# Attention-weighted sum in three 64-column matmuls with one sum each, and one transpose of the result

### What does this kernel compute?

```python
q = (x @ Wq).reshape(N, HEADS, DH)           # x is [4096, 128], DH = 64
k = (x @ Wk).reshape(N, HEADS, DH)
v = (x @ Wv).reshape(N, HEADS, DV)
scores = jnp.einsum('nhd,mhd->hnm', q * SCALE, k)
scores = jnp.where(adj[None, :, :] > 0, scores, NEG_INF)   # adj is [4096, 4096]
attn = jax.nn.softmax(scores, axis=-1)
sat = jnp.einsum('hnm,mhd->nhd', attn, v).reshape(N, V_DIM)
out = jnp.concatenate([sat[:SIZE_U] @ weightr, sat[SIZE_U:] @ weightd], axis=0) + bias
x = layernorm(x + leaky_relu(out, 0.01))
```

### What does the change do?

`weigh` before took a high probability block against both parts of the values (128 columns wide, the two parts in separate columns) and a low block against the high part (64 columns). Now the high block is used in two matmuls of 64 columns, and all three products go into the same 64 columns of PSUM. Before, the two 64-column sums of a head were scaled into two summands, and `turn_sat` added them while it turned them, by two matmuls with the identity that accumulate. Now there is one summand and one plain transpose.

```diff
-        summands = sb("summands", [P, 2, HEADS, DH], F32)
+        summands = sb("summands", [P, HEADS, DH], F32)
...
-                nc.scalar.mul(summands[:, :, h, :], ps[:, SAT + h, 0:2 * DH].rearrange("p (s d) -> p s d", d=DH),
-                              inverse[:, par, h:h + 1]).then_inc(scaled, 1)
+                nc.scalar.mul(summands[:, h, :], ps[:, SAT + h, 0:DH], inverse[:, par, h:h + 1]).then_inc(scaled, 1)
...
             def weigh(h, block, hi, lo, start, stop):
-                v = v_split[:, block, h, :, :].rearrange("p s d -> p (s d)")
-                nc.tensor.matmul(ps[:, SAT + h, 0:2 * DH], hi, v, start=start, stop=False, skip_group_check=True)
-                return nc.tensor.matmul(ps[:, SAT + h, 0:DH], lo, v[:, 0:DH], start=False, stop=stop,
+                sat = ps[:, SAT + h, 0:DH]
+                nc.tensor.matmul(sat, hi, v_split[:, block, h, 0, :], start=start, stop=False, skip_group_check=True)
+                nc.tensor.matmul(sat, hi, v_split[:, block, h, 1, :], start=False, stop=False, skip_group_check=True)
+                return nc.tensor.matmul(sat, lo, v_split[:, block, h, 0, :], start=False, stop=stop,
                                         skip_group_check=True)
...
             def turn_sat(tile):
                 pe.wait_ge(scaled, HEADS * (tile + 1))
-                for s in range(2):
-                    last = nc.tensor.matmul(ps[:, SAT + 1, SIDE_T:SIDE_T + P],
-                                            summands[:, s, :, :].rearrange("p h d -> p (h d)"), ident[:, :],
-                                            start=s == 0, stop=s == 1)
-                last.then_inc(sat_turned, 1)
+                nc.tensor.transpose(ps[:, SAT + 1, SIDE_T:SIDE_T + P], summands[:, :, :].rearrange("p h d -> p (h d)"),
+                                    ident[:, :]).then_inc(sat_turned, 1)
```

### What does the profiler show before the change?

One profiled execution on the slowest core, in us unless ns is written; L12 is line 12 of the kernel. 1 busy time (PEld: TensorE's weight loads), 2 busy tenths in 40 slices (PEclk: granted clock), 3 DMA queues, 4 the chain that ended last, 5 costly groups with the idle time before them and its releaser, 6 DMA issues.

```text
span 614.2 us, 15937 instructions
## 1 busy us (share of the span) xinstructions
PE 578.2 (94%) x6530; PEld 437.4 (71%) x6530; DVE 554.7 (90%) x1022; ACT 466.1 (76%) x599; POOL 461.0 (75%) x294
## 2 busy tenths in 40 slices
PE   6886999999999999999999999999999999999973
PEld 4364686777777777777777777777777777777762
DVE  4798999999999999999999999999999999999942
ACT  4555777788787887778787887878787887878771
POOL 1017677888888788988888888888888888888761
PEclk9998999999999999999999999999999999999997
DMA  7899999999999999999999999999999999999762
GB/s 179 193 208 211 173 194 182 188 195 185 183 196 184 203 181 181 186 193 179 197 187 190 186 202 174 194 180 187 177 200 191 197 190 170 200 191 184 140 118 57
DMA packets 285304, 112.18 MB, mean 183 GB/s; under 512 B 266800, under 2 KB 275760, under 8 KB 284720
## 3 DMA queue, kind: packets, MB, share of 16 engines
q1 hardware_dynamic: 276448, 77.61, 72.0%
q0 software_dynamic: 8784, 33.56, 34.0%
HBM read 69.73 MB, written 2.10 MB: 117 GB/s over the span
## 4 chain that ended last, share of the span: by engine, by line
PE 66%; DMA 15%; ACT 10%; issue 5%; SPq 2%; DVE 1%; POOL 0%; POOLq 0%; DVEq 0%
PE ps L665 24%; PE ps L675 17%; PE ps L681 13%; DMA dt_parts<-d_parts 10%; ACT rows L391 9%; PE ps L682 7%; PE ps L708 3%; DMA q_lo<-dt_parts 2%; SPq L262 2%; DMA mask<-in_adj_dram 2%; DMA x_rows<-in_x_dram 1%; PE ps L716 1%; PE ps L717 1%; PE ps L762 1%; ACT p_hi L397 1%
## 5 line engine op out<-in xcount | busy, mean ns | idle before, releaser
L499 DVE CUSTOM_DVE_ANT_0 rows<-ps,mask 128x1024 f32<-128x1024 f32 x256 | 307.0, 1218 | 22.8 <-PE ps L665 12.4
L391 ACT ACTIVATE rows<-rows,shift,exp_scale 128x2048 f32<-128x2048 f32 x128 | 268.6, 2098 | 0.0
L307 POOL TENSOR_TENSOR d_parts<-rows,d_parts 128x2048 f16<-128x2048 f32 x64 | 262.4, 4100 | 1.8
L302 POOL CAST d_parts<-rows 128x2048 f16<-128x2048 f32 x64 | 121.2, 1894 | 104.5 <-ACT rows L391 75.4
L397 ACT CAST p_hi<-ps 128x1024 f16<-128x1024 f32 x128 | 128.3, 1003 | 53.6 <-PE ps L675 53.6
L510 DVE TENSOR_TENSOR p_lo<-ps,p_hi 128x1024 f16<-128x1024 f32 x128 | 156.5, 1223 | 9.3 <-ACT p_hi L397 8.0
L665 PE MATMUL ps<-k_split,q_hi 128*128 128x512 f16 x512 | 152.9, 380 | 5.5 <-DVE maxes L499 5.4
L665 PE MATMUL ps<-k_split,q_lo 128*128 128x512 f16 x512 | 152.5, 380 | 0.0
L675 PEld LDWEIGHTS ps<-ident,rows 128*128 128x128 f32 x1024 | 117.7, 141 | 42.3 <-ACT rows L391 20.5
L675 PE MATMUL ps<-ident,rows 128*128 128x128 f32 x1024 | 135.3, 275 | 8.5 <-ACT rows L391 3.5
L681 PE MATMUL ps<-v_split,p_hi 128*128 128x128 f16 x1024 | 103.9, 220 | 0.8 <-DVE active L525 0.8
(11 more groups left out here) (65 smaller groups left out, 419.2 us busy)
## 6 DMA issues: line engine op xcount, KB each, us to landing
x_cols<-in_adj_dram POOLq DMA_DIRECT2D x58, 512.0 KB, 7.3
mask<-in_adj_dram POOLq DMA_DIRECT2D x3, 1024.0 KB, 9.7
x_rows<-in_x_dram SPq DMA_DIRECT2D x4, 512.0 KB, 6.3
out_dram<-normed SPq DMA_DIRECT2D x32, 64.0 KB, 6.2
q_hi<-dt_parts SPq DMA_DIRECT2D x4, 256.0 KB, 10.6
q_lo<-dt_parts SPq DMA_DIRECT2D x4, 256.0 KB, 12.3
dt_parts<-d_parts SPq DMA_TRANSPOSE x64, 9.0
q_hi<-dt_parts SPq DMA_DIRECT2D x4, 192.0 KB, 5.0
```

Source lines behind the costliest of these rows:

```text
L302: nc.gpsimd.tensor_copy(d_parts[:, h, 0, :], rows[:, h, SEND_COLS]).then_inc(send_hi_ready, 1)
L307: nc.gpsimd.tensor_tensor(d_parts[:, h, 1, :], rows[:, h, SEND_COLS], d_parts[:, h, 0, :], ALU.subtract)\
L391: nc.scalar.activation(rows[:, h, c], rows[:, h, c], ACT.Exp, bias=shift[:, h:h + 1], scale=exp_scale[:, :], accum_out=sums[:, par, h, par ...
L499: nc.vector.tensor_tensor_reduce(out=rows[:, h, c], in0=wide_scores(par), in1=mask[:, tile_par, c], scale=1.0, scalar=2 * MASKED, op0=ALU. ...
```

### What were the times without the change?

| | before |
|---|---|
| median of 3 runs | 620.66 us (618.40 to 623.41) |
| the profiled execution, its time | 616.35 us |
| the profiled execution, its span | 614.2 us |
| PE (TensorE matmul) busy | 578.2 us, 94% |
| DVE (VectorE) busy | 554.7 us, 90% |
| ACT (ScalarE) busy | 466.1 us, 76% |
| POOL (GpSimd) busy | 461.0 us, 75% |
| chain that ended last, by engine | PE 66%, DMA 15%, ACT 10% |
| L708 (`turn_sat`), 128 matmul instructions, PE busy | 22.1 us |
| L681 and L682 (`weigh`), 4096 matmuls, PE busy | 394.1 us |

### What did the forecast say?

TensorE was taken to bound the kernel: 620.7 us less 13 us from `turn_sat`, with `weigh` unchanged, gave 607.7 us; a quarter to a third of the gain was taken off for VectorE and DMA transposes, giving 611 us, range 604 to 628.

### What happened to the run time?

Change in run time: +1.3%.

| | before | after |
|---|---|---|
| median, both measured side by side | 621.44 us (4 runs, 618.40 to 623.41) | 629.35 us (4 runs, 627.71 to 631.41) |
| ratio to before | | 1.0133, 95% interval 1.0080 to 1.0186 |
| the profiled execution, its time and span | 616.35 us, 614.2 us | 631.41 us, 629.2 us |
| PE busy | 578.2 us | 576.7 us |
| TensorE waits on `dt_parts` (DMA transposes) | 4.1 us | 21.2 us |

The kernel became 8 us slower, and TensorE is not busier. The two traced executions lie further apart than the medians, 631.41 against 616.35 us, so 15 us: the trace before is of a quick execution, the one after of the slowest of its four. Medians are over all runs of a kernel and ratios over its fast runs alone, those within 1.5% of its fastest, so that the two can differ by a microsecond.

What follows compares the result with a forecast made beforehand.

Steps and rivals of the forecast that it cites:

- What bounds the kernel: Steady part: TensorE bounds, busy 168.36 of 170 us; VectorE close behind at 96%, DMA engines busy throughout.
- The saving in `turn_sat`: Four f32 instructions, 0.53 us, become one transpose of 0.12 us: 0.41 us a tile saved, 13 us over 32 tiles.
- The three matmuls: In `weigh`, three 64-column matmuls at 28 ns need 84 ns a block against 85 ns: no change.
- The milder danger: In `weigh`, 2 ns more on each of 6144 matmuls adds 12 us; slower by over 1% had chance 0.21.
- The rival I feared: In `weigh`, weight loads pace the stream: 128 ns a block, 88 us more, about 699 us; chance slower by over 1% 0.21.
- The deduction for what lies behind TensorE: A quarter to a third of the gain taken off for VectorE, 98% busy, and DMA transposes: 607.7 becomes 611 us.

### Why was the prediction wrong?

I forecast 611 us, a gain of 10, and the kernel took 629.35 us, 1.3% slower than before.

**The main cause.** The change takes about 7 us of work off TensorE, but TensorE then waits 21.2 us instead of 4.1 us (in the traced executions, 631.41 and 616.35 us) for the half of the probabilities that the DMA engines transpose. With most of the adjacency loads taken off the DMA engines, the change made the kernel 6.6 us faster (607.68 against 614.32 us) and those waits were 3.4 us. So the loss of 8 us is made where the DMA transposes compete with the other DMA traffic, and not by the array work.

**What bounds the kernel** was said to be TensorE, busy 168.36 of 170 us, with VectorE and the DMA transposes somewhere behind. TensorE and VectorE were read rightly: with room on the DMA engines TensorE was 169.35 us busy, VectorE 97%, and the whole saving arrived. The DMA transposes were read too lightly. They are part of a loop: GpSimd splits a head's probabilities, their transpose is issued 6.6 us after the split began, and GpSimd may begin on this head again only when it has landed. The heads alternate, with a transpose every 8.6 us, so split and transpose share 17.2 us and a transpose has 10.6 us to land. It landed after 9.0 us at the median and 11.7 us at most, so the tail had no room already, and the 7.5 us to be saved over 32 tiles would have taken 0.2 us more from it. When each transpose was held back until the one before had landed, it took 10.4 us, one came every 10.4 us, and the kernel before took 728.00 us, with 89% of its chain in DMA.

**The saving in `turn_sat`** was forecast as 0.41 us a tile, 13 us. The trace shows 0.39 us, and the difference of two kernels with light DMA traffic gives 12.6 us. This step held.

**The three matmuls** were forecast at 84 ns a block, no change. They take 87.5 ns against 85 ns, 5 us in all, and 6.0 us when the new `weigh` was timed alone with light traffic. Here the step was mis-sized: 28 ns for a matmul was a rounded reading, and 24 matmuls of 64 columns in a row take 0.70 us, 29.2 ns each. The milder danger that was named, 2 ns more on each of 6144 matmuls and so 12 us, came true in part: 2.5 ns, but only once for each of the 2048 blocks. The Trainium skill, in "TensorE: Matmul & The Clock Gate", section "Wait — 56ns, not 53.3ns?", has a fixed 2.5 ns on each matmul above its columns at 2.4 GHz. An estimate by that figure is 3 x 29.2 = 87.5 ns for three of 64 columns and 85.0 ns for one of 128 with one of 64; this case's traces agree, 87.5 and 85 ns. The rival I feared, a weight load pacing the stream at 42.5 ns a matmul, did not occur.

**The deduction for what lies behind TensorE**, a quarter to a third of the saving, is the step that failed. It was to go to VectorE and to the transposes. VectorE, 97% busy with light DMA traffic, took none that could be seen. The new `turn_sat` alone, with all DMA traffic, gave 4 to 5 us of its 12.5 (616.31 against 620.04 us); waits on the transposes rose from 4.1 to 13.6 us. The new `weigh` alone cost 10 us (631.29 against 620.04 us) where 5 are its own pace, with 15.3 us of those waits. I let the second limit take a part of a gain; the waits on it took all of the gain and 8 us more.

**What stays open** is why the waits rose so far. A second limit alone would make the gain vanish, not turn it round, and it does not explain why the new `weigh`, which makes TensorE slower, waits more. Late landings are part of the mechanism: 6 of 53 transposes landed over 10.5 us before, 14 with either half of the change, 20 with both. With light traffic none did, in the kernel before, with the new `weigh` alone, or with the whole change. Each late one held GpSimd up, and so delayed the next of its head; GpSimd's waits for transposes grew from 28.8 to 63.2 us. One long wait was followed by 3.4 us at a mean granted clock of 0.60, so such waits can cost more than their length, though in all at most some 3 us. These counts are from one traced execution of each kernel. What pushes single transposes over is not shown. The program of TensorE is fetched by the same DMA engines, 67 packets of 16 KB for 52. A run of the kernel before with 67 pages, made so by waits added to TensorE's program, had no late landing, but these waits made it 17% slower and gave the transposes room; and the changed kernel with light traffic had 67 pages and gained. With light traffic the new `weigh`, pages and all, cost 6.0 us where 5 are its pace, so the pages cost about 1 us at most where there is room; beside full DMA engines they were not isolated. Nor was a shift in when transposes and loads meet, which two runs make likely: with a transpose every 10.3 to 10.4 us in both, the median landing was 8.3 us where 118 KB of adjacency moved during a transpose, and 10.4 us where it was 514 KB.

### What carries over to other kernels?

Before counting on a saving of the busiest engine, follow the buffer of each recurring transfer round: the time to refill it and the time to land must fit in the time between two uses. Here 6.6 us and a landing had 17.2 us, the slowest landings took 11.7 us and not 10.6, and the saving turned into waits. The tail counts and not the median, which hardly moved (9.0 to 9.2 us). Test such a second limit by taking unrelated traffic away, since this leaves the computing engines their work and shows what the change itself is worth (6.6 us faster here against 8 us slower). A matmul cut in two keeps its columns but pays 2.5 ns more each time, which 2048 blocks made into 5 us.

### What did the runs show of the hardware?

Serial order did not help the transposes: held back until the one before had landed, they took 10.4 us each at the median, against 9.0 us where the next was mostly issued before that, and the kernel went from 619 to 728 us. With most of the adjacency loads taken away the median was 7.4 us. And waits that are already met are not free: 16 more instructions behind each score stage of TensorE, which runs four matmuls of 512 columns in about 0.86 us, added 69.8 us of waiting for its sequencer and made the kernel 17.6% slower, and 64 such instructions between the DMA transposes on SyncE made the kernel 9% slower.
